# Ternary weights from 2|w| minus the scale in PSUM, and the first block's squares on ScalarE

**Profiler page.** The page is one execution under the profiler, slowest core; times in us unless marked ns, Lnnn a source line. Parts: engine busy times, 40 slices in busy tenths (PEclk is TensorE's granted clock), DMA queues, the critical chain, the costliest instruction groups (busy, mean ns, idle before and its releaser), DMA issues.

```text
span 76.5 us, 1308 instructions; the slowest of 8 cores (74.4 to 76.5 us)
## 1 busy us (share of the span) xinstructions
PE 66.9 (88%) x473; PEld 51.4 (67%) x473; DVE 50.0 (65%) x126; ACT 45.3 (59%) x94; POOL 17.5 (23%) x25
## 2 busy tenths in 40 slices
PE   2910999999999999999899999999999999999720
PEld 0200355898769975999579959687557689987610
DVE  4912999999999959295997756835022125998240
ACT  3203999999999204585948865757521529891400
POOL 5800046566626730307150000000000000000030
PEclk9999999999999999999999999999999999999999
DMA  0799998100000000000000000000000000000004
GB/s 1 226 164 277 234 349 281 54 0 0 4 9 0 0 0 0 0 0 4 0 0 0 9 0 0 0 0 0 0 9 0 0 0 0 0 0 9 0 0 137
DMA packets 2022, 3.38 MB, mean 44 GB/s; under 512 B 352, under 2 KB 608, under 8 KB 2016
## 3 DMA queue, kind: packets, MB, share of 16 engines
q1 hardware_dynamic: 1872, 3.03, 14.0%
q10 hardware_dynamic: 144, 0.26, 1.2%
HBM read 3.03 MB, written 0.26 MB: 43 GB/s over the span
## 4 chain that ended last, share of the span: by engine, by line
issue 50%; ACT 13%; DVE 13%; DMA 8%; PE 8%; POOL 3%; POOLq 1%; DVEq 1%
DMA wfc<-w_fc 8%; PE ps L370 4%; ACT prob L582 4%; ACT prob L583 4%; DVE prob L748 4%; DVE w_signed L756 3%; DVE ul L775 3%; PE ps L382 2%; POOL q_parts L992 2%; ACT k_st L646 1%; DVE x L806 1%; POOLq L76 1%; POOL gain L957 1%; DVE on_diag L795 1%; DVE prob L755 1%
## 5 line engine op out<-in xcount | busy, mean ns | idle before, releaser
L952 POOL TENSOR_TENSOR w<-prob,w_signed 128x512 fp32r<-128x512 bf16 x8 | 9.9, 1238 | 12.9 <-DVE w_signed L756 12.9
L657 ACT ACTIVATE prob<-ps 128x512 f32<-128x512 f32 x16 | 8.9, 596 | 4.0 <-PE ps L460 4.0
L893 DVE TENSOR_REDUCE nmax<-ps 128x2 fp32r<-128x512 f32 x16 | 10.1, 683 | 1.1 <-PE ps L433 1.0
L957 POOL TENSOR_TENSOR gain<-ms,neg_half 128x2 f32<-128x2 f32 x2 | 1.4, 706 | 34.4 <-DVE ms L790 33.2
L279 PE MATMUL ps<-w,uh 128*128 128x256 f32 x32 | 8.6, 305 | 0.0
L226 PE MATMUL ps<-filler 128*128 128x512 bf16 x17 | 7.1, 545 | 1.4 <-DVE filler L809 1.4
L267 PE MATMUL ps<-xh,w 128*128 128x256 f32 x32 | 7.9, 324 | 0.0
L279 PE MATMUL ps<-w,ul 128*128 128x256 f32 x32 | 7.7, 278 | 0.0
L775 DVE TENSOR_TENSOR ul<-u,uh 128x512 fp32r<-128x512 f32 x8 | 7.0, 887 | 0.4
L235 PE MATMUL ps<-prob,group_ones 128*128 128x512 bf16 x8 | 4.0, 506 | 3.6 <-ACT prob L582 3.6
L460 PE MATMUL ps<-ident_r,nmax 128*128 128x256 f32 x32 | 6.7, 292 | 0.1
(11 more groups left out here) (113 smaller groups left out, 138.6 us busy)
## 6 DMA issues: line engine op xcount, KB each, us to landing
wfc<-w_fc SPq DMA_DIRECT2D x4, 256.0 KB, 6.7
wproj<-w_proj SPq DMA_DIRECT2D x4, 256.0 KB, 8.7
wqkv<-w_qkv SPq DMA_DIRECT2D x1, 384.0 KB, 9.4
x<-hidden ACTq DMA_DIRECT2D x1, 256.0 KB, 6.5
wo<-w_o SPq DMA_DIRECT2D x1, 256.0 KB, 8.7
y<-x SPq DMA_DIRECT2D x2, 128.0 KB, 1.8
rope_sb<-rope SPq DMA_DIRECT2D x1, 16.0 KB, 8.8
```

The costliest lines, as they stand in the source:

```text
L657: e.activation(prob[:, :, w, :], halves(ps[:, ST_BANK[w % NST], :]), ACT.Exp, scale=HD ** -0.5).then_inc(a["exp_done"], 1)
L893: e.tensor_reduce(nmax[:, hp, t, :], halves(ps[:, MAX_BANK[m % NMAX], :]), AX.X, ALU.max, negate=True).then_inc(a["max_done"], 1)
L952: e.tensor_tensor(chunk_out(c), halves(w_mark[:, c, :]), halves(w_signed[:, c, :]), ALU.mult).then_inc(tern_done, 1)
```

**Old kernel.**

| what | value |
|---|---|
| time, median of 3 (lowest, highest) | 78.01 us (77.44, 78.69) |
| time of the profiled execution | 78.26 us |
| its span on the slowest core | 76.5 us |
| TensorE matmuls busy | 66.9 us, 88% |
| VectorE busy | 50.0 us, 65% |
| ScalarE busy | 45.3 us, 59% |
| GpSimd busy | 17.5 us, 23% |

**Computes.**

```python
def ternary_weight(w, group_size=64):
    wb = w.astype(bfloat16)
    wg = wb.reshape(-1, group_size)
    scale = clip(mean(abs(wg), axis=-1, keepdims=True), 1e-08, None)
    q = clip(round(wg / scale), -1.0, 1.0)
    return (q * scale).reshape(w.shape)

def ffn(x, W_fc, W_proj):              # 256 -> 1024 -> 256
    h = square(relu(x @ ternary_weight(W_fc).T))
    hn = h * rsqrt(mean(square(h), axis=-1, keepdims=True) + eps)
    return hn @ ternary_weight(W_proj).T

x = x + 0.5 * ffn(layernorm(x), W_fc, W_proj)
x = x + attention(layernorm(x), Wq, Wk, Wv, Wo)   # 16 heads of 16, 4 key heads, rotary
x = x + 0.5 * ffn(layernorm(x), W_fc, W_proj)
```

**Change tried.** VectorE's mark and product leave. TensorE adds two bf16 matmuls for a chunk, which leave 2|w| minus the scale in PSUM (`excess`); GpSimd makes the signed scale; VectorE makes the final weight in one operation from PSUM and the signed scale. The group sums have three banks instead of two. In the first block ScalarE squares u, and matmuls of ones on column tiles sum the squares, as in the second block. The first scale is made ahead of the statistics of x; the two transposed inputs share one bank and are copied by one operation. The centring of the QKV weights on TensorE moves behind the projections of the first block, and the centring of the output weights on ScalarE moves behind the ninth exponential. Most of TensorE's filler matmuls leave.

```diff
@@ -61,10 +61,11 @@
 ON_ACT = [(0, 0), (1, 0), (1, 1)]
 
 
-SUM_BANK = (0, 1)
-TURN_BANK, H_BANK, Y_BANK, SSQ_BANK = (2, 3), (4, 5, 6, 7), (2, 4), 3
-ROWS_BANK = 0
-WC_BANK = (5, 6)
+SUM_BANK = (0, 1, 3)
+NSUM = len(SUM_BANK)
+TURN_BANK, H_BANK, Y_BANK = 2, (4, 5, 6, 7), (2, 5)
+ROWS_BANK = (4, 0)
+WC_BANK = (6, 7)
...
@@ -230,26 +231,34 @@
                 e.wait_ge(abs_done, c + 1)
                 if c == 0:
                     e.wait_ge(group_ones_made, 3)
-                if c >= 2:
-                    e.wait_ge(scale_done, c - 1)
-                e.matmul(ps[:, SUM_BANK[c % 2], :], group_ones[:], w_abs2[:, c, :],
+                if c >= NSUM:
+                    e.wait_ge(tern_done, c - NSUM + 1)
+                e.matmul(ps[:, SUM_BANK[c % NSUM], :], group_ones[:], w_abs2[:, c, :],
                          start=True, stop=True).then_inc(sum_done, 1)
 
-            def turn(n, banks):
+            def excess(c):
+
+                if c == 0:
+                    e.wait_ge(plus_minus_made, 2)
+                e.wait_ge(scale_done, c + 1)
+                e.matmul(ps[:, SUM_BANK[c % NSUM], :], plus_minus[:, 0, :], w_abs2[:, c, :], start=True, stop=False)
+                e.matmul(ps[:, SUM_BANK[c % NSUM], :], plus_minus[:, 1, :], w_scale[:, c, :],
+                         start=False, stop=True).then_inc(excess_done, 1)
+
+            def turn_inputs():
 
                 for t in range(NT):
-                    e.wait_ge(ln_sem[n]["xn_done"], t + 1)
+                    e.wait_ge(ln_sem[0]["xn_done"], t + 1)
                     for k in range(KD):
-                        mm = e.transpose(ps[:, banks[k], P * t:P * t + P], xn[:, t, P * k:P * k + P], ident[:])
-                        if t == NT - 1:
-                            mm.then_inc(ln_sem[n]["turned"], 1)
+                        mm = e.transpose(inputs_psum(0, k)[:, P * t:P * t + P], xn[:, t, P * k:P * k + P], ident[:])
+                mm.then_inc(ln_sem[0]["turned"], KD)
 
             def centre_weights(k_out):
 
                 if k_out == 0:
                     e.wait_ge(wqkv_in, 16)
                     e.wait_ge(centring_made, 2)
-                e.wait_ge(ffn_sem[0]["relu_done"], 2 + k_out)
+                e.wait_ge(ffn_sem[0]["relu_done"], 3 + k_out)
                 for k in range(KD):
                     mm = e.matmul(ps[:, WC_BANK[k_out], 0:WCOLS], centring[:, int(k != k_out), :], wqkv[:, k, :],
                                   start=k == 0, stop=k == KD - 1)
@@ -271,6 +280,8 @@
             def project_pair(ph, pair):
                 s = ffn_sem[ph]
                 e.wait_ge(s["ul_done"], pair + 1)
+                if pair == 0:
+                    e.wait_ge(s["relu_done"], 2)
                 if ph == 0:
                     e.wait_ge(tern_done, NPAIR + pair + 1)
                 for t in range(NT):
@@ -282,43 +293,30 @@
                     if pair == NPAIR - 1:
                         mm.then_inc(s["y_done"], 1)
 
-            def sum_squares(pair):
-
-                s = ffn_sem[0]
-                e.wait_ge(s["u_done"], pair + 1)
-                for m in range(2):
-                    for t in range(NT):
-                        part = u[:, pair, S * m + P * t:S * m + P * t + P]
-                        mm = e.matmul(ps[:, SSQ_BANK, P * t:P * t + P], part, part,
-                                      start=pair == 0 and m == 0 and t == 0,
-                                      stop=pair == NPAIR - 1 and m == 1, skip_group_check=True)
-                if pair == NPAIR - 1:
-                    mm.then_inc(s["ssq_done"], 1)
-
-            def sum_rows(pair):
-
-                s = ffn_sem[1]
-                if pair in SQ_ON_DVE:
-                    e.wait_ge(s["sq_dve"], SQ_ON_DVE.index(pair) + 1)
+            def sum_rows(ph, pair):
+
+                s = ffn_sem[ph]
+                if pair in SQ_ON_DVE[ph]:
+                    e.wait_ge(s["sq_dve"], SQ_ON_DVE[ph].index(pair) + 1)
                 else:
-                    e.wait_ge(s["sq_act"], SQ_ON_ACT.index(pair) + 1)
+                    e.wait_ge(s["sq_act"], SQ_ON_ACT[ph].index(pair) + 1)
                 if pair == 0:
                     e.wait_ge(dve_const, CONSTANTS)
                 for m in range(2):
                     for t in range(NT):
                         q = NT * m + t
-                        mm = e.matmul(ps[QUAD * q:QUAD * q + QUAD, ROWS_BANK, 0:P], ones[:],
+                        mm = e.matmul(ps[QUAD * q:QUAD * q + QUAD, ROWS_BANK[ph], 0:P], ones[:],
                                       sq[:, pair, S * m + P * t:S * m + P * t + P], start=pair == 0,
                                       stop=pair == NPAIR - 1, skip_group_check=True)
                 if pair == NPAIR - 1:
                     mm.then_inc(s["rows_done"], 1)
 
-            def turn_rows():
-
-                s = ffn_sem[1]
+            def turn_rows(ph):
+
+                s = ffn_sem[ph]
                 e.wait_ge(s["rows_out"], 1)
                 for t in range(NT):
-                    mm = e.matmul(ps[:, ROWS_BANK, P + t:P + t + 1], row_sums[:], pick[:, t:t + 1],
+                    mm = e.matmul(ps[:, ROWS_BANK[ph], P + t:P + t + 1], row_sums[:], pick[:, t:t + 1],
                                   start=t == 0, stop=t == NT - 1, skip_group_check=True)
                 mm.then_inc(s["rows_turned"], 1)
 
...
@@ -326,36 +324,43 @@
             e.wait_ge(filler_made, 1)
             keep_busy(6, H_BANK[3])
             group_sums(0)
-            keep_busy(3, H_BANK[3])
+            keep_busy(2, H_BANK[3])
             group_sums(1)
+            excess(0)
+            keep_busy(1, H_BANK[3])
             e.wait_ge(ident_made, 2)
-            turn(0, TURN_BANK)
+            turn_inputs()
             group_sums(2)
-            keep_busy(1, H_BANK[3])
+            excess(1)
+            keep_busy(2, H_BANK[3])
             group_sums(3)
-            keep_busy(3, H_BANK[3])
             hidden_pair(0, 0)
+            excess(2)
             group_sums(4)
-            keep_busy(1, H_BANK[3])
             hidden_pair(0, 1)
+            excess(3)
             group_sums(5)
-            sum_squares(0)
             hidden_pair(0, 2)
+            excess(4)
             group_sums(6)
             hidden_pair(0, 3)
-            sum_squares(1)
+            excess(5)
             group_sums(7)
+            excess(6)
+            project_pair(0, 0)
+            excess(7)
+            project_pair(0, 1)
+            sum_rows(0, 0)
+            sum_rows(0, 1)
+            project_pair(0, 2)
+            sum_rows(0, 2)
+            project_pair(0, 3)
+            sum_rows(0, 3)
+            turn_rows(0)
             for k in range(KD):
                 centre_weights(k)
-            project_pair(0, 0)
-            sum_squares(2)
-            project_pair(0, 1)
-            sum_squares(3)
-            project_pair(0, 2)
-            project_pair(0, 3)
-
-
-            keep_busy(3, H_BANK[3])
+
+
             for t in range(NT):
                 e.wait_ge(ffn_sem[0]["x_done"], t + 1)
                 for k in range(KD):
...
@@ -583,9 +588,13 @@
                 e.activation(halves(w_sign[:, c, :]), chunk_in(c), ACT.Sign).then_inc(sign_done, 1)
 
             def inputs_high(ph):
+                if ph == 0:
+                    e.wait_ge(ln_sem[0]["turned"], KD)
+                    e.activation(xh[:], halves(ps[:, TURN_BANK, :]), ACT.Copy).then_inc(ffn_sem[0]["xh_done"], KD)
+                    return
                 for k in range(KD):
-                    e.wait_ge(a["xn_done"] if ph else ln_sem[0]["turned"], k + 1)
-                    e.activation(xh[:, k, :], inputs_psum(ph, k), ACT.Copy).then_inc(ffn_sem[ph]["xh_done"], 1)
+                    e.wait_ge(a["xn_done"], k + 1)
+                    e.activation(xh[:, k, :], inputs_psum(1, k), ACT.Copy).then_inc(ffn_sem[1]["xh_done"], 1)
 
             def hidden_pair(ph, pair):
                 s = ffn_sem[ph]
...
@@ -595,6 +604,16 @@
                 e.activation(u[:, pair, :], r[:, pair, :], ACT.Square).then_inc(s["u_done"], 1)
                 if high_on_act(ph):
                     e.activation(uh[:, pair, :], r[:, pair, :], ACT.Square).then_inc(s["uh_act"], 1)
+
+            def hidden_square(ph, pair):
+                s = ffn_sem[ph]
+                e.wait_ge(s["u_done"], pair + 1)
+                e.activation(sq[:, pair, :], u[:, pair, :], ACT.Square).then_inc(s["sq_act"], 1)
+
+            def rows_out(ph):
+                s = ffn_sem[ph]
+                e.wait_ge(s["rows_done"], 1)
+                e.activation(row_sums[:], ps[:, ROWS_BANK[ph], 0:P], ACT.Copy).then_inc(s["rows_out"], 1)
 
             e.dma_start(x[:], hidden).then_inc(x_in, 16)
             magnitudes(0)
...
@@ -611,17 +630,12 @@
             hidden_pair(0, 2)
             hidden_pair(0, 3)
 
+            for pair in SQ_ON_ACT[0]:
+                hidden_square(0, pair)
+            rows_out(0)
             for k in range(KD):
```

(142 more changed lines are left out.)

**Predicted.** Up to the first update of x, VectorE and ScalarE were taken as saturated with TensorE close behind; from attention's inputs TensorE sets the pace. 78.0 + 1.4 + 0.4 = 79.8 us, range 77.8 to 81.0.

**Outcome.** New time over old: 1.0473, so slower.

The changed kernel takes 81.77 us (median of 6, 81.29 to 82.57) against 78.03 us (77.44 to 78.71) before: the ratio is 1.0473, 95% interval 1.0413 to 1.0533, so 3.7 us slower. The profiled execution took 82.57 us, a little more than the others, with a span of 80.8 us on core 3; I therefore compare intervals inside a core, which agree between cores, and not ends of spans. The first weights arrive at a time that differs by up to 3.4 us between cores, so intervals are counted from the first operation on a weight, ScalarE's first 2|w|.

What follows compares the result with a forecast made beforehand.

Steps and rivals of the forecast that it cites:

- the first term of the sum: Up to the start of attention: its inputs come later, entered as +1.4 us in 78.0 + 1.4 + 0.4.
- The second term: Inside attention: output-weight centring behind the ninth exponential delays a copy TensorE waits for, entered as +0.4 us.
- The sum's own upper end: Whole kernel: the summed change was put at -0.2 to +2.4 us; this is the +2.4.
- VectorE's relief: First block's weights: shorter VectorE work ends the last low part near 24 to 25, not 27.0; alone worth 1.5 to 2.5 us.
- The input stage: Ahead of the first block: the early first scale makes the input stage some 0.6 us later, delaying ScalarE.
- The chain of the squares: First block: squares, sums queued among projections, then 2.2 us to the update; first update near 29.8 instead of 28.47.
- The QKV centring: Behind the turn: formerly hidden, 2.3 us long, now from about 28.6 to 30.9; attention's inputs about 1.6 us late.
- The output-weight centring: In attention: 1.7 us of ScalarE behind the ninth exponential delays a copy TensorE waits for by 0.3 to 0.8 us.
- The clock: Whole kernel: the clock was near full and was left so, with no term in the sum.
- The other side: Projections wait on VectorE's weights, order moves forward 2 us, centring fills the gain wait: about 76.3 us; over 2% faster, 0.14.

**Why the prediction was wrong.**

The prediction was 79.8 us, within 77.8 to 81.0; the kernel took 81.77 us. The direction was right, but the loss is 3.7 us and not 1.8.

**The step that failed.** It is the size of the first term of the sum: the inputs of attention were to come 1.4 us later, and the first projection of attention came 3.15 us later (26.01 instead of 22.86 us after the first operation on a weight). About 0.5 of the 1.75 us missing is arithmetic, 0.8 is the chain up to the turn of the row sums, 0.4 the length of the QKV centring, 0.1 the copies behind it. The second term, the output-weight centring, was 0.63 us and not 0.4. The sum's own upper end was +2.4 us.

**The main cause.** In the changed kernel the sums of squares stand between and behind the last two projections in TensorE's list, and behind the last sum come a copy on ScalarE, the turn on TensorE, the mean on VectorE and the gain on GpSimd, 2.22 us together. This chain is longer than what VectorE gives back: the last low part ends 1.86 us earlier, and the first update of x comes 2.28 us later. With the squares part alone put into the old kernel, and TensorE kept busy, the same update came 2.3 us later and the time went to 80.5 from 77.8 us. There the last projection, and the last sum behind it, still waited for VectorE's last low part, and the update followed that by 3.77 to 3.79 us instead of 1.43 to 1.44. In the changed kernel TensorE waits for ScalarE's first squares instead (0.91 us). The new weights with the diagonal kept, with the QKV centring ahead of the projections and the output-weight centring still late, moved the update by about 2.7 us, to a time of 81.7 us: TensorE, with 16 more matmuls of 0.22 us in its list, was busy for 16.6 us without a gap. The two parts together cost no more at the update than the squares part alone does. The likely reason, read from the lists and not tested by itself, is that the change also drops the diagonal's matmuls, 0.89 us a pair, and moves the centring behind the projections. The remaining two terms are the QKV centring, which now holds up the transposes (0.87 us; with it ahead of the projections the interval was 1.45 us again), and the centring of the output weights amid attention (0.63 us).

**VectorE's relief: right, and worth nothing.** The last low part was to end 2 to 3 us earlier; it ended 1.86 us earlier. VectorE then waited 4.46 us for row sums. The 1.5 to 2.5 us named as its worth needed VectorE to set the end, and it no longer did: the update came at 23.69 us with the relief, and at 23.7 in the old kernel with the squares part alone and without it.

**The input stage: mis-sized.** It was put at 0.6 us later and was 1.15, measured at the first ReLU. Part of it is a collision: beside GpSimd's products a VectorE operation on two elements per partition took 0.74 us where the kernel before needed 0.16, and the centring of x took 0.83 instead of 0.62, 0.8 us of VectorE's time together; how much of the 1.15 they make is not shown. With the first scale put back behind the statistics of x the ReLU came 0.6 us earlier on three cores and the time stayed at 81.8 us, so what the early scale costs in the time is open. ScalarE has no wait from that ReLU to the last square, and the interval from ReLU to update was 15.53 to 15.59 us whether the ReLU was early or late.

**The chain of the squares: right in order, short in time.** The first update was forecast near 29.8 us on the old trace's scale, 1.3 later than before; it was 2.3 later. Half a microsecond is the input stage. Three tenths are TensorE: the last sum was forecast 2.1 us after the last square and ended 2.4 us after it. With the third projection put ahead of the sums, and nothing else changed, the update came 1.45 us earlier: that much of the 2.28 us is the order of the list. The tail from the last sum to the update was taken as 2.2 us from the second block and measured 2.22.

**The QKV centring: right place, lost in the sum.** The prediction saw it run after the turn, from 28.6 to 30.9 us. Ahead of transposes that started at 29.0 that is 1.9 us, yet it wrote 1.6 us for the whole stage and put 1.4 into the sum. This step failed in arithmetic and in size, not in mechanism: from its start to the transposes' start the centring took 2.67 us, not 2.3. Measured, the first projection of attention came 3.15 us later: 2.28 by the update and 0.87 by the centring.

**The output-weight centring: right.** It was put at 0.3 to 0.8 us, 0.4 in the sum, by a copy that TensorE waits for. Moved back, it gave 0.62 us in attention on every core. The line to see is TensorE's wait for that copy, in the changed kernel's timeline; the kernel before has no wait at this copy:

```profile
54.71 0.44 PE L490 MATMUL ps<-ident,osb 128*128 128x128 f32 x2 [0.46 <-ACT osb L676]
```

**The clock: right for this kernel.** It was left at full speed, and it stayed there: the granted clock is 1.00 from 20 to 45 us on all eight cores. The late centring fills TensorE's wait ahead of the transposes; that this is what keeps the clock up here is inferred, as no run left that wait empty in the changed kernel. Only 6 of the 17 filler matmuls leave and not most of them, but the three ahead of the transposes are among the six. In the old kernel with the squares part alone, with the same wait, those three fillers and no centring in it, the clock fell and 2.2 us more were lost.

**The other side.** The case for a faster kernel wanted the projections to wait on VectorE's weights and the centring to fill the wait for the gain. The centring did fill it, but it is longer than the wait by 0.87 us, and ScalarE and TensorE came later, not earlier.

**What to carry to other kernels.**

Before work is taken off an engine, ask which engine ends next, and how far behind it is: here VectorE could give back 1.9 us only as long as ScalarE and TensorE had that much room, and the change put work on both. In a list that is executed in order, what the result needs last must stand ahead of what it doesn't need; one projection moved behind the sums was worth 1.45 us for no work saved. When TensorE has to wait for a small result, put work that is due anyway into the wait, but no more than fits; with 1.04 us of the wait left empty, attention ran 1.6 to 3.2 us longer on six of eight cores.

**What the runs showed of the hardware.**

With the squares part alone in the old kernel TensorE had waited 0.40 us for the row sums and 1.04 us for x when on six of eight cores the granted clock fell to the lower of its two levels, 1.2 GHz, half of full speed. On the slowest core it was 0.56 on average over 5 us and 0.75 over the next 5, together about 7 us at half (5 x 0.44 x 2 + 5 x 0.25 x 2), although TensorE was busy for 9.97 of these 10 us. With five fillers more in the gap no core lost it there. The two cores that kept it had waited in the same way, so these runs show what keeps the clock and not where the limit lies. The Trainium skill, page "TensorE: Matmul & The Clock Gate", section "What's actually happening", has the same two levels, 1.2 and 2.4 GHz, set by how busy TensorE has been; by that, the traces agree.

VectorE's operations with one input in PSUM ran at their own speed beside GpSimd's product of two bf16 tiles (0.69 us at 16.18, GpSimd busy from 15.94 to 17.10), those with two inputs in SBUF did not (1.25 instead of 0.68 us at 23.21, GpSimd busy from 22.75 to 23.91). The Trainium skill, page "GPSIMD Engine Reference", section "Specifications", states that GpSimd shares its SBUF interfaces with VectorE and that the contention concerns VectorE's two-port modes and operations with two SBUF inputs; the two rows agree. Which of the two engines is held depends on which begins first: where the low part began ahead of the product, at 18.99 and 20.79, it took its 0.68 us and GpSimd's product 1.54 instead of 1.16. What I had not expected is that it also strikes an operation on 2 elements with a single tensor input, 0.74 us instead of 0.16, on the path of the inputs; whether that operation runs in a two-port mode no row shows:

```profile
12.10 1.15 POOL L974 TENSOR_TENSOR w_signed<-prob 128x512 bf16<-128x512 bf16 x1 [1.09 <-DVE prob L768]
12.54 0.74 DVE L760 TENSOR_SCALAR var_eps<-mv 128x2 f32<-128x2 f32 x1
```

GpSimd ends at 13.25 and VectorE's operation, begun at 12.54, at 13.28. The same operation in the kernel before, with GpSimd idle:

```profile
10.26 0.16 DVE L740 TENSOR_SCALAR var_eps<-mv 128x2 f32<-128x2 f32 x1
```

It took 0.16 us on all eight cores before and 0.73 to 0.74 on all eight after. With the first scale behind the statistics it took 0.16 us on the five cores where GpSimd was idle beside it, and 0.20 and 0.41 us on the three others, where it ended 0.02 to 0.03 us behind GpSimd's product.
